# The bias row of the second FFN product by GpSimd, and smaller moves, in an attention and FFN block

### Which function is being tuned?

```python
q, k, v = x @ Wq.T + bq, x @ Wk.T + bk, x @ Wv.T + bv      # split in heads
q, k = exp(q - max(q)), exp(k - max(k))                    # max over a head's 16 columns
kv = einsum('bhsd,bhse->bhde', k, v); k_sum = sum(k, axis=2)
y = einsum('bhqd,bhde->bhqe', q, kv) / (einsum('bhqd,bhd->bhq', q, k_sum) + 1e-6)
x = layernorm(x + y @ Wo.T + bo)
quantize = lambda W: clip(round(W / (mean(abs(W)) + 1e-5)), -1, 1)
h = relu(x @ quantize(W1).T + b1)
x = layernorm(x + h @ quantize(W2).T + b2)
```

### What does the change do?

GpSimd makes b1 of the odd chunks times W2 itself: for each half of W2 one multiply into two rows per partition and additions into one [128, 256] tile, which it splits in a high and a low part. TensorE totals that over partitions with two matmuls against a matrix of ones in float32r, now ahead of the last chunk of batch 1 and in another bank. The total of |W1| becomes a 257th column of the second k total, and its own matmul goes; the copy of that k total to SBUF and the second kv product now wait for the first weight scale. The last subtraction of batch 1 moves up by one place in GpSimd's queue. The warm-up multiplies a constant that exists before the kernel's own memsets, and is issued before the wait for them. The b2 row is added after VectorE's chunk 5 of batch 1, not after chunk 3, and only the tile that uses bank 7 waits for it.

```diff
-        k_tok = per_batch("k_tok", [P, D])
+        k_tok = per_batch("k_tok", [P, D + 1])
-        B1W2 = 0
+        B1W2 = F2[-1]
...
             def k_total(b):
                 pe.wait_ge(k_tok_ready, (NJ - 1) * (b + 1))
-                mm(ps[:, KV[b], 0:D], ones[:, :], k_tok[b][:, :], True, True).then_inc(ksum_done, 1)
+                cols = D
+                if b == 1:
+                    pe.wait_ge(w_abs, 1)
+                    cols = D + 1
+                mm(ps[:, KV[b], 0:cols], ones[:, :], k_tok[b][:, 0:cols], True, True).then_inc(ksum_done, 1)
...
             def b1_through_w2():
-                pe.wait_ge(b1_set, 3)
-                pe.wait_ge(w_quant, 4)
-                pe.wait_ge(x1lo_ready, ND)
-                for i in range(NF // 2):
-                    for part in (b1_hi, b1_lo):
-                        last = mm(ps[:, B1W2, 0:D], part[:, i, :], w2q[:, 2 * i + 1, :],
-                                  i == 0 and part is b1_hi, i == NF // 2 - 1 and part is b1_lo)
+                pe.wait_ge(ones_r_set, 1)
+                pe.wait_ge(x1lo_ready, ND * NB)
+                for n, part in enumerate((b1w2_hi, b1w2_lo)):
+                    pe.wait_ge(b1w2_part, n + 1)
+                    last = mm(ps[:, B1W2, 0:D], ones_r[:, :], part[:, :], n == 0, n == 1)
                 last.then_inc(b1w2_done, 1)
...
+            full = nc.const_aps.tensor(1.0, [P, P], F32)
+            for _ in range(WARM_UP):
+                mm(ps[:, WARM, 0:P], full, full, True, True)
             pe.wait_ge(const_set, 1)
-            for _ in range(WARM_UP):
-                mm(ps[:, WARM, 0:P], ones[:, :], ones[:, :], True, True)
...
             k_total(1)
-            weight_total(0)
             kv_product(0)
             g_half(1, 1)
-            weight_total(1)
+            second_weight_total()
...
             for f in range(2, NF):
-                if f == NF // 2:
+                if f == NF - 1:
                     b1_through_w2()
                 ffn1(1, (f,))
...
             def k_sum_out(b):
                 act.wait_ge(ksum_done, b + 1)
+                if b == 1:
+                    act.wait_ge(w_scaled, 1)
...
+            def b1_times_w2(half):
+                pool.wait_ge(s_w["consts"], 16)
+                pool.wait_ge(w_quant, 3 + half)
+                odd = lambda ap: ap.rearrange("p (i k) -> p i k", k=2)[:, :, 1]
+                cols = odd(b1_col[:, half * NF // 2:(half + 1) * NF // 2]).unsqueeze(2).to_broadcast([P, NF // 4, D])
+                w = w2q[:, half * NF // 2 + 1:(half + 1) * NF // 2:2, :].bitcast(F32)
+                if half == 1:
+                    pool.wait_ge(b1w2_sum, 1)
+                nc.gpsimd.tensor_tensor(b1w2_two[:, :, :], w, cols, ALU.mult).then_inc(b1w2_product, 1)
+                pool.wait_ge(b1w2_product, half + 1)
+                if half == 0:
+                    nc.gpsimd.tensor_tensor(b1w2[:, :], b1w2_two[:, 0, :], b1w2_two[:, 1, :], ALU.add).then_inc(b1w2_sum, 1)
+                else:
+                    for i in range(NF // 4):
+                        pool.wait_ge(b1w2_sum, 1 + i)
+                        nc.gpsimd.tensor_tensor(b1w2[:, :], b1w2[:, :], b1w2_two[:, i, :], ALU.add).then_inc(b1w2_sum, 1)
+
+            def b1w2_parts():
+                pool.wait_ge(b1w2_sum, 1 + NF // 4)
+                nc.gpsimd.tensor_copy(b1w2_hi[:, :], b1w2[:, :]).then_inc(b1w2_part, 1)
+                pool.wait_ge(b1w2_part, 1)
+                nc.gpsimd.tensor_tensor(b1w2_lo[:, :], b1w2[:, :], b1w2_hi[:, :].bitcast(F32), ALU.subtract).then_inc(b1w2_part, 1)
...
             qk_less_top(1, 2)
+            qk_less_top(1, 3)
             k_over_tiles(1, 1)
-            qk_less_top(1, 3)
             k_over_tiles(1, 2)
...
-            b1_high()
+            nc.gpsimd.tensor_copy(ones_r[:, :], ones[:, :]).then_inc(ones_r_set, 1)
             rstd_1(0, 0)
             rstd_1(0, 1)
-            b1_low()
+            b1_times_w2(0)
             rstd_1(1, 0)
             rstd_1(1, 1)
             for f in range(0, NF, 2):
                 h_low(0, f)
+            b1_times_w2(1)
+            b1w2_parts()
             x1_plus_b2(0)
             x1_plus_b2(1)
```

More of the change, by code:

```diff
@@ L62, in attention_ffn_block @@
         b1_neg = sb("b1_neg", [P, NF])
-        b1_hi = sb("b1_hi", [P, NF // 2, P], F32R)
-        b1_lo = sb("b1_lo", [P, NF // 2, P], F32R)
+        b1w2_two = sb("b1w2_two", [P, NF // 4, D])
+        b1w2 = sb("b1w2", [P, D])
+        b1w2_hi = sb("b1w2_hi", [P, D], F32R)
+        b1w2_lo = sb("b1w2_lo", [P, D], F32R)
         ones = sb("ones", [P, P])
+        ones_r = sb("ones_r", [P, P], F32R)
         minus_half = sb("minus_half", [P, NJ])
         rounder = sb("rounder", [P, 2])
-        wsum = sb("wsum", [P, 2])
+        wsum = sb("wsum", [P, 1])
         w_scale = sb("w_scale", [P, 2])
@@ L112, in attention_ffn_block @@
         O = QT
-        GAMMA = (3, 7)
+        GAMMA = 7
         XT = [(0, 1), (6, 7)]
@@ L170, in attention_ffn_block @@
         b1_set = sem("b1_set")
+        ones_r_set = sem("ones_r_set")
+        b1w2_product = sem("b1w2_product")
+        b1w2_sum = sem("b1w2_sum")
+        b1w2_part = sem("b1w2_part")
         b1w2_done = sem("b1w2_done")
@@ L271, in kv_product @@
                 pe.wait_ge(ksum_ready, b + 1)
+                if b == 1:
+                    pe.wait_ge(w_scaled, 1)
                 pe.wait_ge(s_w["wvo"], 16)
@@ L303, in o_product, with second_weight_total @@
                 last.then_inc(o_done, 1)
[L305 to L309, removed]
+            def second_weight_total():
+                pe.wait_ge(w_abs, 2)
+                pe.wait_ge(qk_added, NB * NJ)
+                mm(ps[:, GAMMA, 0:1], ones[:, :], wsum[:, :], True, True).then_inc(w_total, 1)
             def x1_transpose(b):
@@ L359, in ffn2 @@
                 if b == 0:
-                    if j == 0:
+                    if F2[j] == B1W2:
                         pe.wait_ge(b2_ready, 1)
@@ L428, in sums @@
             def sums(i):
-                w, wq = ((w1, w1q), (w2, w2q))[i]
+                w, wq, total = ((w1, w1q, k_tok[1][:, D:D + 1]), (w2, w2q, wsum[:, :]))[i]
                 for half in range(2):
                     act.wait_ge(s_w[f"w{i + 1}_{half}"], 16)
-                nc.scalar.activation(wq[:, :, :], w[:, :, :], ACT.Abs, accum_out=wsum[:, i:i + 1]).then_inc(w_abs, 1)
+                nc.scalar.activation(wq[:, :, :], w[:, :, :], ACT.Abs, accum_out=total).then_inc(w_abs, 1)
             def w_round(i, half):
@@ L591, in weight_scale @@
             def weight_scale(i):
-                dve.wait_ge(w_total, i + 1)
-                nc.vector.tensor_scalar(w_scale[:, i:i + 1], ps[:, GAMMA[i], 0:1], 1.0 / (D * F), Q_EPS,
+                if i == 0:
+                    dve.wait_ge(ksum_done, 2)
+                    total = ps[:, KV[1], D:D + 1]
+                else:
+                    dve.wait_ge(w_total, 1)
+                    total = ps[:, GAMMA, 0:1]
+                nc.vector.tensor_scalar(w_scale[:, i:i + 1], total, 1.0 / (D * F), Q_EPS,
                                         ALU.mult, ALU.add).then_inc(w_scaled, 1)
@@ L704, in _ @@
                 h_parts(1, f)
-                if f == NF // 2 - 1:
+                if f == NF - 3:
                     b2_row()
@@ L724, in k_over_tiles @@
                     pool.wait_ge(k_tok_ready, (NJ - 1) * b + j - 1)
-                before = qk_exp[b][:, 0, D:2 * D] if j == 1 else k_tok[b][:, :]
-                nc.gpsimd.tensor_tensor(k_tok[b][:, :], before, qk_exp[b][:, j, D:2 * D], ALU.add).then_inc(k_tok_ready, 1)
+                before = qk_exp[b][:, 0, D:2 * D] if j == 1 else k_tok[b][:, 0:D]
+                nc.gpsimd.tensor_tensor(k_tok[b][:, 0:D], before, qk_exp[b][:, j, D:2 * D], ALU.add).then_inc(k_tok_ready, 1)
             def on_all_tiles(rows):
```

### What does the profiler show before the change?

How to read it: one execution, slowest core, us unless ns; L and a number is a source line. 1 busy time by engine, 2 the same in 40 slices (tenths; PEclk the granted TensorE clock), 3 DMA queues, 4 the chain that set the end, 5 groups by cost and what they waited for, 6 DMA issues and landing times.

```text
span 77.9 us, 1106 instructions; the slowest of 8 cores (77.0 to 77.9 us)
## 1 busy us (share of the span) xinstructions
PE 72.0 (92%) x376; PEld 57.3 (74%) x376; DVE 54.5 (70%) x115; ACT 41.0 (53%) x62; POOL 40.5 (52%) x58
## 2 busy tenths in 40 slices
PE   4999999999999999999999999999999999999600
PEld 4963444443787699989698888888889999999500
DVE  0000069999889979999889999998778096666540
ACT  6000002344499999996929598999274004433320
POOL 3000007899999905214453197560099998544420
PEclk9999999999999999999999999999999999999999
DMA  0799999999930079690000000000009991017211
GB/s 2 251 287 266 366 269 279 300 307 217 311 147 0 0 111 158 104 171 3 4 0 0 0 0 0 8 4 0 0 10 171 166 172 23 8 61 272 71 67 67
DMA packets 4854, 9.07 MB, mean 116 GB/s; under 512 B 368, under 2 KB 3184, under 8 KB 4848
## 3 DMA queue, kind: packets, MB, share of 16 engines
q1 hardware_dynamic: 2736, 6.90, 29.0%
q0 software_dynamic: 2112, 2.10, 18.7%
HBM read 5.85 MB, written 1.05 MB: 89 GB/s over the span
## 4 chain that ended last, share of the span: by engine, by line
PE 69%; POOL 11%; issue 7%; DVE 7%; ACT 2%; POOLq 1%; DVEq 0%
PE ps L241 65%; POOL k_tok L726 6%; POOL qk_pre L716 4%; DVE qk_max L546 3%; DVE qk_pre L541 2%; PE ps L321 2%; PE ps L291 2%; ACT q_t L466 1%; POOLq L35 1%; POOL rstd L772 1%; DVE stats L657 1%; DVE xs L655 1%; DVE xs L665 1%; ACT m L461 0%; POOL shift L777 0%
## 5 line engine op out<-in xcount | busy, mean ns | idle before, releaser
L716 POOL TENSOR_TENSOR qk_pre<-qk_pre,qk_max 128x512 f32<-128x512 f32 x8 | 9.4, 1182 | 11.3 <-DVE qk_max L546 11.3
L241 PE MATMUL ps<-w2q,h_hi 128*128 128x256 f32 x64 | 14.6, 276 | 0.0
L241 PE MATMUL ps<-w2q,h_lo 128*128 128x256 f32 x64 | 14.6, 276 | 0.0
L426 ACT ACTIVATE qk_exp<-qk_pre 128x512 f32<-128x512 f32 x8 | 5.1, 632 | 15.9 <-POOL qk_pre L716 15.7
L541 DVE TENSOR_TENSOR qk_pre<-ps,bqk_rows 128x512 f32<-128x512 f32 x8 | 5.5, 683 | 10.5 <-PE ps L241 10.4
L749 POOL TENSOR_TENSOR h_lo<-qk_pre,h_hi 128x512 fp32r<-128x512 f32 x8 | 11.2, 1811 | 1.9 <-ACT qk_pre L489 1.9
L241 PEld LDWEIGHTS ps<-w2q,h_hi 128*128 128x128 f32 x64 | 12.0, 188 | 0.0
L241 PEld LDWEIGHTS ps<-w2q,h_lo 128*128 128x128 f32 x64 | 12.0, 188 | 0.0
L494 ACT ACTIVATE xs<-xs,shift,rstd 128x256 f32<-128x256 f32 x7 | 4.2, 604 | 11.0 <-POOL shift L777 11.0
L241 PE MATMUL ps<-x_hi,w1q 128*128 128x512 f32 x32 | 9.9, 400 | 0.0
L241 PE MATMUL ps<-x_lo,w1q 128*128 128x512 f32 x32 | 9.6, 391 | 0.0
(11 more groups left out here) (76 smaller groups left out, 131.6 us busy)
## 6 DMA issues: line engine op xcount, KB each, us to landing
w<-w_t SPq DMA_DIRECT2D x4, 512.0 KB, 12.5
xs<-bo_b_rows POOLq DMA_DIRECT2D x4, 512.0 KB, 5.7
xs<-x SPq DMA_DIRECT2D x2, 512.0 KB, 11.9
lead_sb<-lead_second SPq DMA_DIRECT2D x1, 512.0 KB, 5.8
xt_second<-x_second SPq DMA_DIRECT2D x1, 512.0 KB, 7.2
wvo<-wvo_t SPq DMA_DIRECT2D x1, 512.0 KB, 13.1
out<-xs SPq DMA_DIRECT2D x1, 512.0 KB, 2.7
out<-xs SPq DMA_DIRECT2D x4, 128.0 KB, 1.8
```

The lines of the kernel that those rows point to most:

```text
L241: return nc.tensor.matmul(dst, lhs, rhs, start=start, stop=stop)
L426: nc.scalar.activation(qk_exp[b][:, j, :], qk_pre[:, j, :], ACT.Exp).then_inc(exp_done, 1)
L716: nc.gpsimd.tensor_tensor(heads(qk_pre[:, j, :]), heads(qk_pre[:, j, :]), qk_max[:, j, :].unsqueeze(2).to_broadcast([P, 2 * HEADS, HD]), A ...
```

### How long did it take before?

| | |
|---|---|
| median of 3 runs | 79.61 us (79.48 to 79.75) |
| profiled execution, its own time | 79.69 us |
| its span on the slowest core | 77.9 us (cores: 77.0 to 77.9) |
| granted TensorE clock, by core | 0.989 to 1.0 |
| busy: PE, DVE, ACT, POOL | 72.0, 54.5, 41.0, 40.5 us |
| share of the last-ending chain: PE, POOL, DVE | 69%, 11%, 7% |
| q and k subtraction, 128x512 on POOL | 1182 ns mean, x8 |
| low part of h, 128x512 on POOL | 1811 ns mean by group, x8 |
| loads that add bo or b2, issue to landing | 5.7 us, x4 |
| first load of x and weights, issue to landing | 3.8 us, 384 KB |

### What was expected?

The prediction took TensorE to bound every part the change touches. It summed 0.1 (front) + 0.25 (middle) + 0.70 (bias row) - 0.15 (stall) = 0.9 us, so 79.61 becomes 78.7 us, range 78.2 to 79.5.

### Faster or slower?

The kernel needs nearly the same time, 0.48% less.

The changed kernel takes 79.26 us, the median of 11 runs (78.83 to 79.73), where the kernel before, run beside it, takes 79.75 us. The ratio is 0.9952, 95% interval 0.9934 to 0.997: about 0.38 us faster. 0.9 us had been forecast.

A forecast was written before the change was run, and what follows sets the result against it.

The forecast's parts named there:

- The bias row: Ahead of the second FFN product: eight matmuls cost 0.93 us net, two take 0.23, which returns 0.70 us.
- GpSimd's chain behind it: One multiply of 512 columns, four operations of 256, handovers: about 4.0 us, ready at 56.05; TensorE arrives at 56.3.
- a stall: TensorE waiting for GpSimd's bias row at the last chunk: 0.15 us taken off in the likeliest case.
- The case that the prediction made for a slower kernel: GpSimd and VectorE hold each other up, late rows stall TensorE: 80.0 us; slower by over 0.3% had chance 0.10.
- The subtraction moved up: Middle: the last exp and the second k total come about 0.2 us sooner.
- The first weight total removed: Middle: its weight loads, 0.41 us from 26.35, are gone; of 0.5 us freed in the middle, 0.25 kept.
- ScalarE's chain: Middle, through the first rounding: does not move, waiting for VectorE's scale at 27.2; copies of M still end at 32.10.
- The warm-up: Front: starting about 0.3 us earlier gains only 0.1 us, since the lead load arrives at about 4.5.
- The load that adds b2: Second batch: goes out 1.4 us later, lands near 63.7, before TensorE wants the first bank back at 64.7.

### Why the prediction missed the size

The prediction counted 0.9 us from four terms; the change brought 0.38 us (ratio 0.9952). The main cause is that GpSimd's first multiply of b1 by W2 runs while VectorE normalises the last tiles of batch 0. The two normalisations take 1.50 us, not 0.73, and TensorE's first FFN product starts 0.33 us later, counted from the first VectorE instruction. With the multiply held back until VectorE was through, they took 0.73 us again, that product started 0.28 us sooner and the ratio was 0.992 (0.9905 to 0.9934). With that one multiply put into the kernel before, they took 1.46 us, the product started 0.31 us later and the kernel was slower, 1.0042 (1.0016 to 1.0068). The remaining 0.05 us of the 0.33 are 0.19 us lost by a second k total that came later, less 0.14 us gained by the removed weight total, where 0.25 us had been counted on from the two.

Point by point:

- **The bias row, forecast to return 0.70 us: right.** From the first load of the first FFN product to that of the second it is 15.79 us, and was 16.50: 0.71 us.
- **GpSimd's chain behind it, forecast at 4.0 us and just fitting, with 0.15 us taken off for a stall: right in length, and the stall didn't come.** From 52.66 to 56.63 us it took 3.97 us, and TensorE arrived 0.33 us later. That is not owed to the collision: with the multiply held, both came sooner and TensorE still arrived 0.32 us later (56.31 and 56.63).
- **The same work's first half was not priced at all. This is the step that failed most.** The prediction followed the half of the bias row that TensorE waits for and left out the first multiply and add, because GpSimd had idle time there. The time was idle, but not free: it lay over VectorE's normalisations, and stretched they were on the path. The kernel before held its own GpSimd work there back with a wait for these normalisations; the change took that instruction out, and the wait with it. The case that the prediction made for a slower kernel named exactly this hold-up of GpSimd and VectorE (a subtraction of 2.04 us where others take 1.06), and applied it only to the second half.
- **The subtraction moved up, forecast to bring the k total 0.2 us sooner: wrong in sign.** It came 0.22 us later (15.82 us after the first VectorE instruction, before 15.60). The prediction read the last exp as the thing to hasten, and the exp did come sooner, at 24.28 instead of 24.45. But GpSimd had its subtraction and k sums to do one behind the other all that time, so nothing waited for it. It was through with the subtraction and the first k sum 0.04 us later than before; the next k sum, which reads the first one's result, then started 0.14 us behind it, where before it had followed the subtraction at once. VectorE's multiply by the first k total now met a 1.06 us subtraction instead of a 0.73 us sum and took 2.16 us instead of 1.83, but by the trace that is not what delayed the second k total. With the subtraction back in its place beside the held multiply, the k total came at 15.63 and the first FFN product at 31.36 instead of 31.55 us.
- **The first weight total removed, part of the 0.25 us kept in the middle: too large.** Its loads took 0.41 us, but its one-column matmuls hid behind those of the k total. From the start of the k total's matmuls to that of the kv product's it was 0.68 us with it (26.02 to 26.70) and 0.54 us without (26.31 to 26.85), and 0.14 us was what arrived at the first FFN product (31.50 to 31.36 us after the first VectorE instruction) once the multiply was held and the subtraction back in its place. In the changed kernel the late k total ate it. Nor did ScalarE's chain stand still, as had been forecast: the first weight scale now comes with the k total, 0.22 us later, and the copies of M ended 0.28 us later, both counted from the first VectorE instruction. With all of the change but the bias row, the ratio was 0.9987 (0.9961 to 1.0014), no gain.
- **The warm-up, forecast at 0.1 us: open.** It starts at 0.77, not 0.98, but on the slowest core the lead load landed at 4.84, and TensorE waited 0.45 us for it. The cores' fronts differ by 1.0 us in one run before and by 1.4 us after, and no run took the warm-up alone. The core with the latest front reached its first VectorE instruction at 10.42 and 10.54 us in the two traces at full clock with the old warm-up, and at 10.13 to 10.63 us in the four with the new one: no gain can be read from them.

The sum by the trace of the slowest cores: +0.07 at the front, +0.33 from there to the first FFN product, -0.71 for the bias row, which is -0.31 us, the second FFN product at 58.11 instead of 58.42. With the multiply held and the subtraction back the ratio was 0.9883 (0.9855 to 0.9912), 0.93 us, where its trace gives 0.14 + 0.71 = 0.85. That this is about the forecast sum is chance: the forecast had it with 0.1 us at the front, 0.25 in the middle and 0.15 off for a stall that didn't come.

One more number was missed without effect. The load that adds b2 was to go out 1.4 us later; it went out 2.3 us later (58.65 instead of 56.39), since TensorE came to the bias row at 56.96 and not at 56.3, and VectorE could add it only behind chunk 5, at 57.93. VectorE's first residual of the second norm, which waits for that load, started at 64.56 instead of 62.29, and TensorE showed no idle time there.

### What carries over to other kernels?

Idle time of an engine is not free capacity: before giving GpSimd an elementwise instruction, look at which VectorE instruction on the critical path it will lie over, and hold it until that one is through. A wait that an old instruction carried may be there for that reason; look before it goes. Where GpSimd and VectorE must overlap, put the shortest instruction beside the critical one. An instruction that lies between two dependent ones of its engine covers their handover (0.14 us here); moved away, it uncovers it. A matmul removed between others is worth the change in distance between its neighbours' starts, not the length of its loads.

### What did the runs show of the hardware?

VectorE and GpSimd shut each other out. A GpSimd product of two SBUF operands (1.04 us) stretched two VectorE normalisations of 128x256, SBUF to SBUF, from 0.73 to 1.50 us, and was not stretched itself. A VectorE product of 1.22 us became 1.83 us over a GpSimd sum of 0.73 and 2.16 us over a subtraction of 1.06. The engine held up was let in 0.13 to 0.20 us before the recorded end of the other's instruction. By the Trainium skill, "SBUF — State Buffer", section "Who interferes with whom", VectorE and GpSimd share one pair of ports as an exclusive lock for a whole instruction, on which a VectorE operation can meet a GpSimd one that reads SBUF if it has two SBUF inputs, or is a tensor_scalar, copy or cast in a two-port mode. The traces agree for the product with two SBUF inputs and for the normalisation, which is a tensor_scalar; whether that one ran in a two-port mode no run shows. By the same section of the Trainium skill a VectorE instruction with at most one SBUF input, outside these modes, does not contend with GpSimd. The trace agrees: VectorE's residual add, with one input in PSUM, took 0.68 us beside GpSimd's sum of 0.72 us at 40.4 us. That the shared port is the reason is that page's; the runs show the times and that overlap is what makes them.

The same kernel met two clocks. On one chip the granted clock was 0.81 from about 10 us on and the kernel before took 89.94 us. In the traces from the other chips it was 1.00, the upper level of 2.4 GHz, from 10 to 60 us, and the kernel before took 79.6 to 79.8 us (medians). The lower clock changes not only the size but the order of events: the extra GpSimd multiply beside the kernel before cost 0.3 us at 1.00 and nothing at 0.81 (ratio 0.9991, 0.997 to 1.0013), where by the trace it started only after the normalisations.
